# Attention plus routed FFN on one core: jobs at new steps, two inputs transposed by TensorE, small VectorE operations as scalar_tensor_tensor

### Which function is being tuned?

```python
# x, ctx: (16, 256, 256) f32; HEADS = 8, DIM_HEAD = 64; 8 experts, FW = 512
def layer(x, ctx):
    n = layernorm(x)
    q, k1, v1 = n @ Wq1, n @ Wk1, n @ Wv1
    k2, v2 = ctx @ Wk2, ctx @ Wv2
    k, v = concat([k1, k2], 1), concat([v1, v2], 1)        # 512 keys
    x = x + (softmax(q k^T / 8) v) @ Wo + bo
    h = layernorm(layernorm(x)) * gamma + beta
    shared = silu(h @ bq(sw1).T) @ bq(sw2).T
    probs = softmax(h @ router_w.T); e = argmax(probs)
    return x + shared + max(probs) * (silu(h @ bq(ew1[e]).T) @ bq(ew2[e]).T)

def bq(W):     # ternary weights, one scale for each row
    scale = clip(mean(abs(W), -1), 1e-5)
    return clip(round(W / scale), -1, 1) * scale
```

### What was edited?

The steps of nearly all jobs are new; the low part of a front job is now issued two steps after the job instead of one, and ScalarE issues it behind the high part of the probabilities. x and context are no longer split and transposed by DMA: PE transposes the f32 tiles (four 128x128 blocks each) into an FB bank as front jobs XT and CT, and ScalarE and VectorE take the high and low part from there, so that there are 12 front jobs per batch. The split of the context on ScalarE and GpSimd is gone. Nine small tensor_scalar, tensor_tensor and copy operations of VectorE are written as scalar_tensor_tensor, and so is the norm of x. x1 has a tile of its own.

```diff
-Q0, Q1, K0, V2, K1, K2, V3, K3, V0, V1 = range(10)
-FRONT_AT = {Q0: -14, Q1: -12, K0: -10, V2: -9, K1: -8, K2: -6, V3: -4, K3: -3, V0: -2, V1: 0}
-FRONT = 10
-LOAD_AT = -30
-C_HI_AT = -24
-C_LO_AT = -23
-STATS_X_AT = -22
-POW_X_AT = -21
-NORM_X_AT = -20
-X_LO_AT = -19
-TURN_X_AT = -18
-TURN_C_AT = -17
+XT, CT, Q0, Q1, K0, V2, K1, K2, V3, K3, V0, V1 = range(12)
+FRONT_AT = {XT: -13, CT: -12, Q0: -10, K0: -9, Q1: -8, K1: -7, K2: -5, V2: -4, V3: -2, K3: -1, V0: 0, V1: 1}
+FRONT_HI, FRONT_LO = 1, 2
+LOAD_AT = -26
+STATS_X_AT = -17
+POW_X_AT = -16
+NORM_X_AT = -15
 O_HI_AT = (13, 21)
 O_LO_AT = (14, 22)
 TURN_O_AT = (15, 23)
-WO_AT = (17, 25)
-X2_AT = (18, 26)
-STATS_2_AT = (19, 26)
-POW_2_AT = 27
-H_AT = 28
-H_HI_AT = 29
-H_LO_AT = 29
-TURN_H_AT = 30
-ROUTE_AT = 32
-LOGITS_AT = 33
-HOT_AT = 34
-EXP_AT = 34
-ESUM_AT = 36
-UP_AT = (35, 37)
-US_AT = (36, 38)
-GATE_HI_AT = (37, 39)
-GATE_LO_AT = (38, 40)
-RANK_AT = 39
-DEST_AT = 40
-ID_AT = 41
-DOWN_AT = 43
-RES_AT = 44
-RESIDUAL_AT = 45
-SCATTER_AT = 46
+WO_AT = (18, 26)
+X2_AT = (19, 27)
+STATS_2_AT = (20, 27)
+POW_2_AT = 28
+H_AT = 29
+H_HI_AT = 30
+H_LO_AT = 31
+TURN_H_AT = 32
+ROUTE_AT = 36
+LOGITS_AT = 37
+EXP_AT = 38
+HOT_AT = 38
+ESUM_AT = 40
+UP_AT = (38, 40)
+US_AT = (39, 41)
+TANH_AT = (40, 42)
+GATE_AT = (41, 43)
+GATE_HI_AT = (42, 44)
+GATE_LO_AT = (43, 45)
+RANK_AT = 44
+DEST_AT = 45
+ID_AT = 46
+DOWN_AT = 47
+RES_AT = 48
+RESIDUAL_AT = 49
+SCATTER_AT = 50
...
-ROWSCALE_AT = 13
-ROWSCALE_OUT_AT = 14
-WEIGHT_AT = (-17, -16, -15, -11, -7, -3)
+ROWSCALE_AT = 16
+ROWSCALE_OUT_AT = 17
+WEIGHT_AT = (-12, -11, -10, -8, -5, -3)
 ROUTER_AT = -9
 GAMMA_AT = -5
 BETA_AT = -1
 PADS_AT = 1
-FIRST, LAST = -36, (B - 1) * UNITS + SCATTER_AT + 2
+FIRST, LAST = -30, (B - 1) * UNITS + SCATTER_AT + 2
+FRONT_ORDER = [(b, j) for s, b, j in sorted((b * UNITS + at, b, j) for b in range(B) for j, at in FRONT_AT.items())]
+FRONT_RANK = {bj: n for n, bj in enumerate(FRONT_ORDER)}
...
-            def turn_x(b):
-                sp.wait_ge(xs_ready, b + 1)
-                at_least(sp, f_full, (b - 2) * FRONT + FRONT)
-                sp.dma_start_transpose(xt[b % 2][:, :, :, :].rearrange("p a c (t k) -> p (a c t) k", k=P),
-                                       flat(xs[:, :, :, :, :], "p a c t k -> p (a c t k)")).then_inc(x_turned[b % 2], 16)
-
-            def turn_c(b):
-                sp.wait_ge(cs_ready, b + 1)
-                at_least(sp, f_full, (b - 2) * FRONT + FRONT)
-                sp.dma_start_transpose(ct[b % 2][:, :, :, :].rearrange("p a c (t k) -> p (a c t) k", k=P),
-                                       flat(cs[:, :, :, :, :], "p a c t k -> p (a c t k)")).then_inc(c_turned[b % 2], 16)
...
-            def c_lo(b):
-                pool.wait_ge(c_hi_ready, b + 1)
-                g.tensor_tensor(cs[:, 1, :, :, :], c_in[:, :, :].rearrange("p t (c k) -> p c t k", k=P),
-                                cs[:, 0, :, :, :], ALU.subtract).then_inc(cs_ready, 1)
...
-            def c_hi(b):
-                act.wait_ge(c_loaded, 16 * (b + 1))
-                at_least(act, c_turned[(b - 1) % 2], 16 * ((b - 1) // 2 + 1))
-                a_(cs[:, 0, :, :, :], c_in[:, :, :].rearrange("p t (c k) -> p c t k", k=P), ACT.Copy)\
-                    .then_inc(c_hi_ready, 1)
-
             def front_hi(b, j):
-                f = b * FRONT + j
-                act.wait_ge(f_full, f + 1)
-                if j in (Q0, Q1):
+                n = FRONT_RANK[b, j]
+                act.wait_ge(f_full, n + 1)
+                if j in (XT, CT):
+                    at_least(act, f_full, front_done(b - 2, *FRONT_AT))
+                    a_((xt if j == XT else ct)[b % 2][:, 0, :, :], fb2[n % 2], ACT.Copy).then_inc(f_hi, 1)
+                elif j in (Q0, Q1):
                     at_least(act, scores_ready, (b - 1) * 8)
-                    n = 0 if j == Q0 else 1
-                    a_(q_hl[b % 2][:, 0, 2 * n:2 * n + 2, :], fb2[j % 2], ACT.Copy, scale=1.0 / WSCALE).then_inc(f_hi, 1)
+                    c = 0 if j == Q0 else 2
+                    a_(q_hl[b % 2][:, 0, c:c + 2, :], fb2[n % 2], ACT.Copy, scale=1.0 / WSCALE).then_inc(f_hi, 1)
                 elif j in (K0, K1, K2, K3):
                     at_least(act, scores_ready, (b - 1) * 8)
                     c = {K0: 0, K1: 1, K2: 2, K3: 3}[j]
-                    a_(k_hl[b % 2][:, 0, c, :], FB[j % 2][:, :], ACT.Copy, scale=1.0 / WSCALE).then_inc(f_hi, 1)
+                    a_(k_hl[b % 2][:, 0, c, :], FB[n % 2][:, :], ACT.Copy, scale=1.0 / WSCALE).then_inc(f_hi, 1)
                 else:
                     at_least(act, pv_done, (b - 1) * UNITS)
                     kb = {V0: 0, V1: 1, V2: 2, V3: 3}[j]
-                    a_(v_hl[b % 2][:, 0, kb, :], FB[j % 2][:, :], ACT.Copy, scale=1.0 / WSCALE).then_inc(f_hi, 1)
+                    a_(v_hl[b % 2][:, 0, kb, :], FB[n % 2][:, :], ACT.Copy, scale=1.0 / WSCALE).then_inc(f_hi, 1)
...
+                if (bj := front_due(s, FRONT_HI)) is not None:
+                    front_hi(*bj)
...
-                v.tensor_scalar(ve1[:, :], mv1[:, :, 1], EPS, None, ALU.add).then_inc(ve1_ready, 1)
+                v.scalar_tensor_tensor(ve1[:, :], mv1[:, :, 1], EPS, mv1[:, :, 1], ALU.add, ALU.max).then_inc(ve1_ready, 1)
 
             def norm_x(b):
                 dve.wait_ge(rs1_ready, b + 1)
-                at_least(dve, x_turned[(b - 1) % 2], 16 * ((b - 1) // 2 + 1))
-                for i in range(TB):
-                    last = v.tensor_scalar(x1[:, i, :], x_in[b % XRING][:, i, :], mv1[:, i, 0:1], rs1[:, i:i + 1],
-                                           ALU.subtract, ALU.mult)
+                at_least(dve, f_full, front_done(b - 1, XT))
+                for i in range(TB):
+                    last = v.scalar_tensor_tensor(x1[:, i, :], x_in[b % XRING][:, i, :], mv1[:, i, 0:1],
+                                                  rs1[:, i:i + 1].broadcast_to([P, D]), ALU.subtract, ALU.mult)
                 last.then_inc(x1_ready, 1)
-                for i in range(TB):
-                    last = v.tensor_scalar(xs[:, 0, :, i, :], x_in[b % XRING][:, i, :].rearrange("p (c k) -> p c k", k=P),
-                                           mv1[:, i, 0:1], rs1[:, i:i + 1], ALU.subtract, ALU.mult)
-                last.then_inc(x1_ready, 1)
-
-            def x_lo(b):
-                dve.wait_ge(x1_ready, b * 2 + 2)
-                v.tensor_tensor(xs[:, 1, :, :, :], x1[:, :, :].rearrange("p t (c k) -> p c t k", k=P), xs[:, 0, :, :, :],
-                                ALU.subtract).then_inc(xs_ready, 1)
 
             def front_lo(b, j):
-                dve.wait_ge(f_hi, b * FRONT + j + 1)
+                n = FRONT_RANK[b, j]
+                dve.wait_ge(f_hi, n + 1)
+                if j in (XT, CT):
+                    t = (xt if j == XT else ct)[b % 2]
+                    v.tensor_tensor(t[:, 1, :, :], fb2[n % 2], t[:, 0, :, :], ALU.subtract).then_inc(f_lo, 1)
+                    return
                 if j in (Q0, Q1):
-                    n = 0 if j == Q0 else 1
-                    hi, lo = (flat(q_hl[b % 2][:, k, 2 * n:2 * n + 2, :], "p c t -> p (c t)") for k in range(2))
+                    c = 0 if j == Q0 else 2
+                    hi, lo = (flat(q_hl[b % 2][:, k, c:c + 2, :], "p c t -> p (c t)") for k in range(2))
                 elif j in (K0, K1, K2, K3):
                     c = {K0: 0, K1: 1, K2: 2, K3: 3}[j]
                     hi, lo = (k_hl[b % 2][:, k, c, :] for k in range(2))
                 else:
                     kb = {V0: 0, V1: 1, V2: 2, V3: 3}[j]
                     hi, lo = (v_hl[b % 2][:, k, kb, :] for k in range(2))
-                v.scalar_tensor_tensor(lo, FB[j % 2][:, :], 1.0 / WSCALE, hi, ALU.mult, ALU.subtract).then_inc(f_lo, 1)
+                v.scalar_tensor_tensor(lo, FB[n % 2][:, :], 1.0 / WSCALE, hi, ALU.mult, ALU.subtract).then_inc(f_lo, 1)
...
-                    v.tensor_scalar(ve2[:, :], mv2[:, :, 1], EPS * EPS / (1.0 + EPS), None, ALU.add).then_inc(ve2_ready, 1)
+                    v.scalar_tensor_tensor(ve2[:, :], mv2[:, :, 1], EPS * EPS / (1.0 + EPS), mv2[:, :, 1], ALU.add, ALU.max).then_inc(ve2_ready, 1)
...
-                v.tensor_tensor(exps[:, :, :], logits[:, :, :], spread(top[:, :], TE, 2), ALU.subtract).then_inc(exps_in, 1)
+                for i in range(TB):
+                    v.scalar_tensor_tensor(exps[:, i, :], logits[:, i, :], top[:, i:i + 1], least[:, :], ALU.subtract, ALU.min)\
+                        .then_inc(exps_in, 1)
...
-                then(v.tensor_tensor(place[:, :, :], place[:, :, :], hot16[:, :, :], ALU.mult))
+                then(v.scalar_tensor_tensor(flat(place[:, :, :], "p t e -> p (t e)"), flat(place[:, :, :], "p t e -> p (t e)"), 1.0,
+                                            flat(hot16[:, :, :], "p t e -> p (t e)"), ALU.mult, ALU.mult))
                 then(v.tensor_reduce(dest_f[:, :], place[:, :, :], AX.X, ALU.add))
```

(118 more changed lines are left out.)

### What does the profiler show before the change?

One profiled execution on the slowest core, in us unless ns is written; L12 is line 12 of the kernel. 1 busy time (PEld: TensorE's weight loads), 2 busy tenths in 40 slices (PEclk: granted clock), 3 DMA queues, 4 the chain that ended last, 5 costly groups with the idle time before them and its releaser, 6 DMA issues.

```text
span 1030.5 us, 21711 instructions
## 1 busy us (share of the span) xinstructions
PE 722.3 (70%) x7536; PEld 488.8 (47%) x7536; DVE 754.6 (73%) x1494; ACT 540.1 (52%) x1172; POOL 547.7 (53%) x509
## 2 busy tenths in 40 slices
PE   0877786768777775768685868586878864358874
PEld 0444454545545453535363636354546543246663
DVE  4766879596959595969596968787878684357875
ACT  1465675555556564646465656465656661124442
POOL 2054656565656565657565666566655673313333
PEclk9988999898878898988898878888888975569998
DMA  7289876868676878595958685768785873146662
GB/s 225 67 190 174 154 147 121 157 130 153 134 147 121 162 121 160 106 179 107 183 95 172 116 173 105 160 128 163 125 157 111 169 134 77 31 102 150 146 139 59
DMA packets 424563, 140.46 MB, mean 136 GB/s; under 512 B 398457, under 2 KB 416774, under 8 KB 424456
## 3 DMA queue, kind: packets, MB, share of 16 engines
q1 hardware_dynamic: 420024, 126.35, 64.3%
q0 software_dynamic: 4432, 12.72, 3.9%
HBM read 26.26 MB, written 15.76 MB: 41 GB/s over the span
## 4 chain that ended last, share of the span: by engine, by line
DVE 37%; PE 17%; SPq 14%; DMA 12%; issue 9%; POOL 5%; ACT 4%; DVEq 0%; ACTq 0%; POOLq 0%
DMA ot<-o_hl 8%; PE TBK L299 6%; DVE neg_max L801 5%; PE FB L299 4%; SPq L454 4%; DVE tern L940 3%; PE S L1148 2%; SPq L368 2%; SPq L376 2%; DVE us L887 2%; POOL p_hl L501 2%; SPq L388 2%; DVE gate L892 2%; DVE q_hl L797 2%; DVE w_abs L907 2%
## 5 line engine op out<-in xcount | busy, mean ns | idle before, releaser
L501 POOL TENSOR_TENSOR p_hl<-probs,p_hl 128x512 f16<-128x512 f32 x256 | 317.7, 1242 | 286.4 <-ACT p_hl L645 284.0
L638 ACT ACTIVATE probs<-S,neg_max 128x512 f32<-128x512 f32 x256 | 174.5, 682 | 108.9 <-DVE neg_max L801 85.8
L645 ACT ACTIVATE p_hl<-probs 128x512 f16<-128x512 f32 x256 | 160.0, 626 | 45.7 <-DMA pt<-p_hl 45.6
L299 PEld LDWEIGHTS O<-v_hl,pt 128*128 128x128 f16 x3072 | 139.1, 106 | 51.1 <-DVE o_sb L811 18.7
L801 DVE TENSOR_REDUCE neg_max<-S 128x2 f32<-128x1024 f32 x128 | 155.6, 1215 | 8.9 <-PE S L1148 8.7
L299 PE MATMUL O<-v_hl,pt 128*128 128x64 f16 x3072 | 146.2, 204 | 18.5 <-DVE o_sb L811 13.9
L299 PE MATMUL FB<-xt,w_hl 128*128 128x256 f16 x768 | 108.6, 289 | 65.7 <-DVE k_hl L797 40.3
L299 PEld LDWEIGHTS FB<-xt,w_hl 128*128 128x128 f16 x768 | 71.3, 103 | 113.5 <-issue 54.8
L1148 PE MATMUL S<-k_hl,q_hl 64*128 64x512 f16 x768 | 119.8, 423 | 2.5 <-ACT probs L638 2.4
L797 DVE SCALAR_TENSOR_TENSOR v_hl<-FB,v_hl 128x512 f16<-128x512 f32 x64 | 44.0, 688 | 65.8 <-ACT v_hl L633 64.2
L571 POOL DMA_INDIRECT out<-x_in,slot_idx x39 | 37.9, 971 | 80.7 <-DVE x_in L1058 77.6
(11 more groups left out here) (168 smaller groups left out, 1567.2 us busy)
## 6 DMA issues: line engine op xcount, KB each, us to landing
w_raw<-in_L_ffn_expert_w SPq DMA_DIRECT2D x16, 512.0 KB, 4.4
k_hl<-rows SPq DMA_DIRECT2D x39, 132.0 KB
x_in<-in_x SPq DMA_DIRECT2D x16, 256.0 KB, 3.0
c_in<-in_ctx SPq DMA_DIRECT2D x16, 256.0 KB, 3.4
pt<-p_hl SPq DMA_TRANSPOSE x256, 3.3
rows<-rec SPq DMA_DIRECT2D x1, 2080.0 KB, 7.6
w_raw<-in_L_ffn_shared_w SPq DMA_DIRECT2D x2, 512.0 KB, 6.9
k_hl<-rows SPq DMA_TRANSPOSE x39, 2.8
```

What stands on the lines that cost most here:

```text
L299: last = nc.tensor.matmul(o, l, r, start=(start and n == 0), stop=(n == len(terms_) - 1))
L501: g.tensor_tensor(p_hl[u % 3][:, 1, :], probs[u % 3][:, :], p_hl[u % 3][:, 0, :], ALU.subtract)\
L638: a_(probs[u % 3][:, :], S2[u // 2 % 2][:, u % 2, :], ACT.Exp, bias=neg_max[:, u // 2 % 4, u % 2:u % 2 + 1], accum_out=sums[:, u % 32:u % ...
L645: a_(p_hl[u % 3][:, 0, :], probs[u % 3][:, :], ACT.Copy).then_inc(p_hi_ready, 1)
```

### What were the times without the change?

| | |
|---|---|
| median of 3 runs | 1033.51 us (1027.89 to 1036.34) |
| profiled execution | 1032.23 us, span 1030.5 us, mean granted clock 0.856 |
| busy over the span | PE 722.3 (70%), DVE 754.6 (73%), ACT 540.1 (52%), POOL 547.7 (53%) |
| chain that ended last | DVE 37%, PE 17%, SPq 14%, DMA 12%, issue 9%, POOL 5%, ACT 4% |
| VectorE maximum, 128x1024 | x128, 1215 ns each |
| VectorE low part of a front job, 128x512 | 678 to 688 ns each |
| longest waits of PE in 400 to 604 us | for DMA ot<-o_hl 13.5 us, for DVE k_hl 11.3 us |

### What was predicted before the run?

Fixed orders and handoffs, mostly through VectorE, were taken to bind, no engine being full. A gain of 3.7 us per batch, 59 us over 16, plus some 4 us in the start gave 1033.5 - 63 = 970 us, range 932 to 1010.

### Did it help?

Faster: a run takes 11.1% less time than it did.

The kernel after takes 917.49 us (median of 4 runs, 914.74 to 921.17) against 1033.15 us (4 runs): ratio 0.8887, 95% interval 0.8836 to 0.8938, so 116 us less. The profiled execution has a span of 913.0 us and a mean granted clock of 0.921.

A forecast was written before the change was run, and what follows sets the result against it.

The forecast's parts named there:

- What binds the kernel: Steady state: no engine full (VectorE busy 40 of 51 us per batch); fixed orders and handoffs bind, chain mostly through VectorE.
- The two-source forms escape the wait, VectorE loses some 9 us per batch: Small VectorE operations: rewriting avoids about 0.9 us waits each; 5.5 us weight scaling, 1.4 destinations, about 1 others per batch.
- the 3.7 us per batch: Loop: net gain per batch, from about 6 us saved in the chain, not all of which stays; 59 us over 16.
- The norm and split of x: VectorE work on x: 3.9 us per batch was to become about 2.7.
- The tiny operations of 0.16 us: Other tiny operations lasting 0.16 us, taken to suggest that the two-source form escapes the wait of about 0.9 us.
- Two of some 22 DMA transpositions are also gone: DMA transpositions per batch: two of some 22 removed; no time was given for it.
- The 4.94 us of ot: Transposition in front of the output product, read in the chain as lasting 4.94 us.
- The output product gets a step more: Output product placed one step further behind its 4.94 us transposition; no separate gain was given.
- The added work: PE: eight f32 transposes of about 0.3 us, 2.5 us per batch; two more FB-bank jobs, low part one step later.
- The rival, waits in the two banks: Four front jobs on two banks stall PE about 1 us at some five places per batch; clock falls; 1055 us; slower 0.08.
- Start and end: Outside the loop: some 4 us saved in the start; the table and 39 expert tiles, about 170 us, unchanged.

### Why was the prediction wrong: the direction held, the size and the cause did not?

**Main cause.** The kernel fell from 1033 to 917 us chiefly because PE no longer waits for transpositions that stood behind others in SyncE's queue, nor VectorE for what PE makes from them. In the kernel before, ot, the transposed attention output of a batch's first 128 rows, was issued on average 4.4 us after its data were ready, in the kernel after 0.2 us. Turning x and context by PE, alone, gave 75.5 us (1029.5 to 954.0 us); putting two transpositions per batch that nobody uses back into the queue took 44.6 us of that again (998.6 us), while putting the old split back took 12 us. The remaining 19 us were not isolated.

The new steps from the output product to the scatter (the back half), alone, gave 55 us (1034.2 to 979.2 us). They let PE ask for ot three steps after its issue instead of two and for ht four instead of two, and they move the row scales and the shared FFN as well; which of these brings how much was not isolated. Both parts shorten the same waits, so together, with the old forms, they gave 123 us (911.0 us) and not 140.

**What binds the kernel: right.** The prediction said that fixed orders and handoffs bind, as no engine was full. Per batch VectorE's work went only from 39.6 to 38.5 us, its idle time from 10.8 to 5.3 us. That the chain runs mostly through VectorE left out SyncE's queue, which stood for 14% of it.

**"The two-source forms escape the wait, VectorE loses some 9 us per batch": wrong, the first failed step.** On it rested most of the 3.7 us per batch that the prediction took as its gain. VectorE's work fell by 26 us over the kernel, 1.6 us per batch. With the old forms at the new steps the kernel took 911 us, no more than with the new ones. The nine small operations did become shorter, from 101.8 to 66.2 us over the kernel, but with their old forms at the new steps they took only 59.8 us: it was the place. The norm and split of x gave about the 1.2 us per batch that was forecast. About half of both came back, as other operations of VectorE became longer, most of all the second norm (th), hot, gate and under. Around one small operation of the new form in the kernel after the timeline shows VectorE and then GpSimd (start us, us):

```profile
454.56 0.15 DVE L888 SCALAR_TENSOR_TENSOR w_mean<-w_abs,least 128x2 f32<-128x2 f32 x1
454.74 1.01 DVE L892 SCALAR_TENSOR_TENSOR w_half<-w_mean 128x2 f32<-128x2 f32 x1
455.67 0.15 DVE L893 SCALAR_TENSOR_TENSOR w_half<-w_mean 128x2 f32<-128x2 f32 x1
455.74 1.12 DVE L895 SCALAR_TENSOR_TENSOR down_scale<-w_mean 128x2 f32<-128x2 f32 x1
```

```profile
454.56 1.17 POOL L487 TENSOR_TENSOR o_hl<-o_sb,o_hl 128x512 f16<-128x512 f32 x1
455.69 1.15 POOL L482 TENSOR_TENSOR p_hl<-probs,p_hl 128x512 f16<-128x512 f32 x1
```

L892 starts inside GpSimd's operation and ends at 455.75, with GpSimd's at 455.73; L895 ends at 456.86, GpSimd's next at 456.84. In the kernel before a tensor_scalar did the same and ended at 419.80, with GpSimd's operation at 419.78:

```profile
418.61 1.17 POOL L506 TENSOR_TENSOR o_hl<-o_sb,o_hl 128x512 f16<-128x512 f32 x1
418.71 1.09 DVE L917 TENSOR_SCALAR w_half<-w_abs 128x2 f32<-128x2 f32 x1
```

That part of the mechanism (a wait for GpSimd's current operation) was right; what was wrong was that another form with its inputs in SBUF escapes it. The tiny operations of 0.16 us in which the prediction saw a sign of that are mostly reciprocals, reductions and ones that read PSUM. These stay short wherever they fall (the 64 reciprocals of the kernel after last 158 to 180 ns, and 26 of them start inside an operation of GpSimd), so they said nothing of a form with two inputs in SBUF. One with two such inputs that the change did not touch, hot<-score,best, lasted 174 to 176 ns in all 16 cases of the kernel before, where it never started inside an operation of GpSimd; in the kernel after nine start inside one and last 874 ns or more. The Trainium skill, page "SBUF — State Buffer", section "Who interferes with whom", says that a VectorE instruction with two SBUF inputs contends with a GpSimd instruction that reads SBUF, just as one in a two-port mode does. The rows of L892 and L895, 1.01 and 1.12 us for 0.15 us of work, agree with it.

**"Two of some 22 DMA transpositions are also gone": named, but given no price, the second failed step; the largest term was missing.** In the kernel before each held the queue for 1.25 us, the queue waited up to 4.1 us for xs ahead of xt, and then for nine microseconds it issued xt, ht, ct and ot and one pt. The measured price is 75.5 us, with the split and the waits for it; the two transpositions by themselves account for 44.6 us of it, 3.0 us per batch. The 4.94 us of ot that the prediction read in the chain were the time from issue to landing; the 4.4 us in line before the issue were not in it.

**"The output product gets a step more": right in kind, too small.** The back half was given no term of its own. PE's waits for ot and ht were 13.5 and 8.6 us in four batches. None is left, and the steps of the back half are worth 55 us alone, 33 to 38 us on top of the other changes.

**The added work: right.** A transpose takes 281 ns for an estimate of 0.3 us, so eight are 2.2 us per batch. What the prediction did not count is that the granted clock of the steady stretch rose from 0.87 to 0.95, so that PE's work per batch fell all the same, from 37.1 to 36.0 us; what this gave the whole time was not isolated.

**The rival, waits in the two banks: they came, but did not decide.** In a stretch of 204 us PE's waits for low parts in the banks rose from 17.5 us (11.3 for k, 6.2 for v) to 31.2 us, some 2.4 us more per batch. But with the new steps of the front jobs, their low part two steps behind and the turns still by DMA, the kernel went to 1014.6 us, 15 us faster and not slower. The granted clock did not fall: over the loop it rose from 0.86 to 0.94.

**Start and end.** The start gave 8.5 us for the 4 forecast, the part behind the loop 4.5 us. So the loop carried the error: 104.5 us for the 59 forecast, 6.6 us per batch for 3.7.

### What carries over to other kernels?

Where many DMA transpositions share one issuing queue, draw the queue in order of time, and price each by the time for which it holds back those behind it and by the waits in front of it: here a pair per batch cost 3.0 us although its results were not used. Moving a transposition to PE can be worth more than it costs there: here 2.2 us of PE per batch took the place of two DMA transpositions and their split, and the kernel lost 4.7 us per batch. When small operations of VectorE are long, compare their ends with GpSimd's before rewriting them: here a tensor_scalar and a form with two inputs in SBUF waited alike; another place helped.

### What did the runs show of the hardware?

- A VectorE operation of 128x2 or 128x4 with the form scalar_tensor_tensor and inputs in SBUF lasts 0.15 us alone and up to 1.17 us when it starts inside a GpSimd operation with SBUF inputs; it ends with it. The tensor_scalar form lasts 0.16 to 1.13 us in the same way. Reciprocals and reductions of that size stay at 0.16 to 0.18 us inside a GpSimd operation too.
- Two transpositions per batch whose results nobody uses, which only occupy SyncE's queue and the DMA engines, cost 3.0 us per batch. Issue and transfer were not separated by a run. For the ot that follows them in the queue, the time from ready to issue rose from 0.5 to 2.2 us; from issue to landing it took 5.7 us, where a kernel with the new steps of the front jobs as well and without the pair had 4.8 us. That speaks for the queue as the larger part.
